# Two lanes instead of three for the indirect DMAs of a two-layer macaron kernel

## Chip, cores and metric

One Trainium2 chip, one core of it. The metric is the device time of one execution in microseconds (us); lower is better.

## What is computed

The reference is a stack of six residual blocks over 2048 rows of 128 numbers (8 sequences of 256): layer 0 is half an expert network, a gated attention, half an expert network again; layer 1 is the same with a linear attention in the middle. Cut to what matters:

```
x = L0_attn_x                                    # (8, 256, 128)
x = x + 0.5 * L0_ffn(layernorm(x), ...)
x = x + L0_attn(layernorm(x), ...)               # relu(q k / n)^2 v, gated
x = x + 0.5 * L0_ffn(layernorm(x), ...)
x = x + 0.5 * L1_ffn(layernorm(x), ...)
x = x + L1_attn(layernorm(x), ...)               # causal linear attention, 16 heads
x = x + 0.5 * L1_ffn(layernorm(x), ...)

def ffn(x):                                      # 8 experts, each row goes to its best 2
    xn = rms_norm(x) ; scores = xn @ w_router.T
    w, idx = top_2(scores)
    y_k = (u * silu(gate)) @ w_down[idx_k]       # u, gate = xn @ w_up[idx_k]
    return sum_k w_k * y_k + x
```

## The kernel before

The 2048 rows are four groups of 512 (`NB = 4`), each kept in SBUF as four tiles of 128 rows. There are four expert steps (`s` = 0 to 3, two in each layer), each of them over the four groups, so 16 pairs of step and group.

**How rows reach their experts.** The router gives every row two experts. VectorE works out for each of the 1024 (row, expert) pairs of a group its position in a DRAM buffer in which the rows of one expert stand together, each expert's part filled up to whole tiles of 128: 15 tiles a group. GpSimd then writes the rows there with indirect DMAs, 128 rows of 512 B at a time: 4 tiles x 2 experts = 8 DMAs, a *scatter* (`route` on GpSimd, line 504). SyncE loads the buffer back in rounds of four tiles (`load_rows`, line 387); TensorE transposes them and multiplies tile after tile with the weights of its expert, which SyncE loads by a number that it reads from memory (`load_up`). The results go to a second DRAM buffer, and 8 indirect DMAs fetch for every row its two results, a *gather* (`gather`, line 525; for the last pair of step and group `gather_early`, line 545, from a buffer that holds the first eight tiles, while the other seven are summed on TensorE by one-hot matrices). VectorE adds them to the row with their weights (`combine`, line 734), in two halves: the first waits for the first four DMAs of the gather, the second for the other four.

**What sets the order.** Every engine runs the same loop over slots, one for each of the 240 tiles (`SLOTS`) and some before and after. What an engine does in a slot is written down in tables (`COMBINE`, `ATTENTION`, `ROUTE`, `GATHER`, ...), as distances from the end of a pair of step and group. Between engines there are semaphores only. Each engine works in its order, so whoever waits holds back all that follows on the same engine. For the first rows of a pair SyncE stops in `load_rows` until the whole scatter has landed; behind it in its queue are the loads of expert weights and the stores of results. In `combine` VectorE stops until the half of the gather has landed; behind it are the products of the coming tiles.

**Lanes.** An indirect DMA may only be issued when an earlier one on the same lane has landed. `flight` holds for each lane the semaphore of its latest DMA and the value that tells of its landing; `lane_free` waits for it. With `LANES = 3` the eight DMAs of a batch use the lanes 0, 1, 2, 0, 1, 2, 0, 1, so each one waits for the one three before it (at a batch's start, for those of the batch before). Every scatter and every half of a gather has one semaphore for each lane, and `load_rows` and `combine` wait for all of them; `on_lane` counts how many DMAs of a range are on a lane.

```
def lane_free(k):
    if flight[k] is not None:
        pool.wait_ge(*flight[k])
```

In slots where the linear attention needs it, GpSimd also computes four products of keys and values (line 559), in order with its DMAs.

Of the kernel before, what the change touches and what calls it, by code (L numbers as in the profile page):

```python
# [22 lines left out]
P = 128  # L23
NT = 512
TB = NT // P
NB = 4
# [108 lines left out]


LANES = 3


def on_lane(k, first, n):  # L140

    return sum(at % LANES == k for at in range(first, first + n))
# [28 lines left out]
def macaron(nc, x, up0, down0, up1, down1a, down1b, router, norm, att0_w, att0_qk, att0_out, att0_cols,  # L171
            att1_w, att1_out, bias_rows, out):
    ctx = ExitStack()
    with ctx:
# [3 lines left out]
        def sem(name):  # L178
            return ctx.enter_context(nc.semaphore(name))
# [125 lines left out]
        scattered = [[sem(f"scattered{g}_{k}") for k in range(LANES)] for g in range(NG)]  # L305
        rows_loaded = [sem(f"rows_loaded{i}") for i in range(4)]
        y_stored = [sem(f"y_stored{i}") for i in range(4)]
        gathered = [[[sem(f"gathered{b}_{h}_{k}") for k in range(LANES)] for h in range(2)] for b in range(NB)]
# [53 lines left out]
        def _(sp):  # L362
# [86 lines left out]
        def _(pool):  # L449
# [34 lines left out]
            flight = [None] * LANES  # L484
# [6 lines left out]
            def route(s1, b, o, t):  # L491
# [3 lines left out]
                if last_of(s1, b) and 0 <= c < CH[g]:  # L495
                    if c == 0:
                        pool.wait_ge(pos_ready, gidx(s1, g))
                        if turns(s1, g) == 1:
                            pool.wait_ge(zero_stored[g], 16 * ((TILES[g] + 3) // 4))
                    for k2 in range(2):  # L500
                        at = 2 * c + k2
                        lane = at % LANES
                        lane_free(lane)
                        pool.indirect_dma_start(out=xg_d[g], out_offset=bass.IndirectOffsetOnAxis(ap=pos[g][:, at:at + 1], axis=0),  # L504
                                                in_=xs(Z, GROUPS[g][c // TB], c % TB * P, P), in_offset=None,
                                                bounds_check=TILES[g] * P - 1, oob_is_err=False).then_inc(scattered[g][lane], 16)
                        flight[lane] = (scattered[g][lane], 16 * (on_lane(lane, 0, 2 * CH[g]) * (turns(s1, g) - 1) + on_lane(lane, 0, at + 1)))

            def gather(s, b, o, t):
# [4 lines left out]
                if 0 <= c < TB:  # L514
# [6 lines left out]
                    for k2 in range(2):  # L521
                        at = 2 * i + k2
                        lane = (2 * c + k2) % LANES
                        lane_free(lane)
                        pool.indirect_dma_start(out=gath[b % 2][:, (TB * k2 + c) * P:(TB * k2 + c + 1) * P], out_offset=None,  # L525
                                                in_=y_d[g], in_offset=bass.IndirectOffsetOnAxis(ap=pos[g][:, at:at + 1], axis=0),
                                                bounds_check=TILES[g] * P - 1, oob_is_err=False).then_inc(gathered[b][c // 2][lane], 16)
                        flight[lane] = (gathered[b][c // 2][lane], 16 * (on_lane(lane, TB * (c // 2), TB) * s + on_lane(lane, TB * (c // 2), 2 * (c % 2) + k2 + 1)))

            def gather_early(c):  # L530
# [10 lines left out]
                for k2 in range(2):  # L541
                    at = 2 * c + k2
                    lane = at % LANES
                    lane_free(lane)
                    pool.indirect_dma_start(out=gath[b % 2][:, (TB * k2 + c) * P:(TB * k2 + c + 1) * P], out_offset=None,
                                            in_=early_d, in_offset=bass.IndirectOffsetOnAxis(ap=early_pos[:, at:at + 1], axis=0),
                                            bounds_check=(LATE + 1) * P - 1, oob_is_err=False).then_inc(gathered[b][c // 2][lane], 16)
                    flight[lane] = (gathered[b][c // 2][lane], 16 * (on_lane(lane, TB * (c // 2), TB) * s + on_lane(lane, TB * (c // 2), 2 * (c % 2) + k2 + 1)))
# [136 lines left out]
        def _(dve):  # L685
# [597 lines left out]
```

## Time and profile before

| | us |
|---|---|
| median of 3 runs | 736.26 |
| lowest and highest | 728.95, 741.62 |
| the profiled execution | 741.62 |
| its span | 739.9 |

The profile is of one execution. Its span is the time from the first to the last instruction of the program; times in the rows below count from the span's start. Engines: PE is TensorE (PEld its weight loads), DVE is VectorE, ACT is ScalarE, POOL is GpSimd, SPq is SyncE's queue of DMA issues. `L504` is line 504 of the kernel. "out<-in" names what an instruction writes and reads.

Busy time, as shares of the span: PE 84%, DVE 62%, POOL 38%, ACT 36%.

### The profile page before, as it was taken

Reading aid. Unit: us, or ns where it says so; the run is one execution under the profiler, and the core shown is the slowest. Engines: PE = TensorE matmul, PEld = TensorE weight load, DVE = VectorE, ACT = ScalarE, POOL = GpSimd, SP = SyncE. Lnnn points to the kernel's source line nnn. Section 1 sums busy time; section 2 is a strip of 40 time slices with the busy share of each in tenths; the row PEclk is TensorE's granted clock in tenths of the full one; section 3 lists DMA queues with packets and bytes.
Section 4 is the critical chain, followed back from the end, with each engine's and each line's share of the span. In section 5 each row is a group of like instructions: output and inputs, shape, how many; then the busy total and the mean of one; then the engine's idle time right before and its main releaser. Section 6 shows DMA issues by size and latency. Waiting matters only on the chain.

```text
span 739.9 us, 15773 instructions
## 1 busy us (share of the span) xinstructions
PE 620.9 (84%) x4590; PEld 567.5 (77%) x4590; DVE 456.0 (62%) x1649; ACT 264.9 (36%) x549; POOL 281.8 (38%) x327
## 2 busy tenths in 40 slices
PE   1688798987969888778888987989979979988977
PEld 1377778777768787777877987978868968877966
DVE  7765545827448257455445664967967969763445
ACT  2134342532514324333323344326326326323221
POOL 2444552160440613563514446044245147052314
PEclk9999999999998999989899999979969989999989
DMA  7388786645545457757656885645645645657752
GB/s 257 102 242 277 220 248 181 181 125 163 163 126 157 125 166 207 229 171 231 204 155 192 246 246 162 170 135 153 189 137 142 196 123 163 203 156 230 236 138 74
DMA packets 113271, 133.59 MB, mean 181 GB/s; under 512 B 10931, under 2 KB 76227, under 8 KB 112806
## 3 DMA queue, kind: packets, MB, share of 16 engines
q1 hardware_dynamic: 104998, 115.79, 53.9%
q0 software_dynamic: 8192, 16.79, 7.6%
q8 instruction: 42, 0.69, 0.4%
q14 instruction: 39, 0.32, 0.1%
HBM read 103.83 MB, written 28.71 MB: 179 GB/s over the span
## 4 chain that ended last, share of the span: by engine, by line
PE 50%; DVE 26%; issue 9%; DMA 6%; another core or an unknown queue 3%; ACT 3%; POOL 2%; POOLq 0%; DVEq 0%; SPq 0%
PE up_gate L1052 13%; PE up_gate L1045 10%; PE y L1006 8%; DVE hidden L698 4%; DVE x_res L745 3%; DMA rows_dram<-rms_out,rows_of 2%; PE side L1067 2%; PE y L1008 2%; PE side L1133 2%; DMA y_rows<-y_dram,rows_of 2%; PE side L1149 2%; PE side L1083 1%; DVE root_square L725 1%; DVE root_square L724 1%
## 5 line engine op out<-in xcount | busy, mean ns | idle before, releaser
L698 DVE TENSOR_TENSOR hidden<-up_gate,hidden 128x256 f32<-128x256 f32 (+1 forms) x240 | 115.5, 489 | 193.7 <-ACT hidden L593 79.1
L504 POOL DMA_INDIRECT rows_dram<-rms_out,rows_of x128 | 129.8, 1014 | 249.7 <-DVE rows_of L855 183.2
L1052 PE MATMUL up_gate<-rows_T,up 128*128 128x128 f32 x1440 | 196.6, 287 | 21.0 <-ACT rows_T L598 8.7
L1052 PEld LDWEIGHTS up_gate<-rows_T,up 128*128 128x128 f32 x1440 | 182.1, 200 | 30.0 <-issue 15.6
L525 POOL DMA_INDIRECT y_rows<-y_dram,rows_of x120 | 121.0, 1008 | 183.5 <-issue 119.3
L593 ACT ACTIVATE hidden<-up_gate 128x256 f32<-128x256 f32 (+1 forms) x240 | 103.9, 436 | 240.8 <-PE up_gate L1045 112.8
L1045 PE MATMUL up_gate<-rows_T,up 128*128 128x128 f32 x960 | 139.5, 291 | 13.4 <-issue 9.0
L1045 PEld LDWEIGHTS up_gate<-rows_T,up 128*128 128x128 f32 x960 | 126.4, 203 | 24.1 <-issue 22.1
L1006 PE MATMUL y<-down,hidden 128*128 x480 | 77.9, 287 | 16.7 <-DVE hidden L698 14.8
L1006 PEld LDWEIGHTS y<-down,hidden 128*128 128x128 f32 x480 | 67.1, 202 | 18.4 <-issue 18.4
L1006 PE MATMUL y<-down_a,hidden 128*128 x480 | 75.9, 282 | 0.0
L598 ACT ACTIVATE rows_T<-side,norm 128x512 f32<-128x512 f32 x64 | 42.3, 661 | 81.0 <-PE side L1067 41.2
L1006 PEld LDWEIGHTS y<-down_a,hidden 128*128 128x128 f32 x480 | 65.9, 199 | 0.0
L586 ACT ACTIVATE y_tile<-y 128x512 f32<-128x512 f32 x64 | 36.5, 570 | 48.9 <-PE y L1008 25.0
L1008 PE MATMUL y<-down_b,hidden 96*128 x240 | 48.0, 282 | 0.0
L1067 PE MATMUL side<-ident,rows 128*128 128x128 f32 x236 | 37.9, 282 | 8.0 <-DVE row_of L850 4.4
L1008 PEld LDWEIGHTS y<-down_b,hidden 96*128 96x128 f32 x240 | 37.9, 198 | 0.1
L1078 PE MATMUL side<-ident,rms_out 128*128 128x128 f32 x64 | 12.4, 326 | 29.4 <-DVE rms_out L730 22.6
L1067 PEld LDWEIGHTS side<-ident,rows 128*128 128x128 f32 x236 | 28.8, 146 | 9.3 <-issue 8.6
L1078 PEld LDWEIGHTS side<-ident,rms_out 128*128 128x128 f32 x64 | 8.5, 165 | 31.0 <-issue 16.2
L610 ACT ACTIVATE x_res<-x_res,b_skip_add,b_skip_mul 128x128 f32<-128x128 f32 x64 | 26.2, 482 | 8.7 <-issue 4.9
L745 DVE SCALAR_TENSOR_TENSOR x_res<-y_rows,w_first,x_res 128x128 f32<-128x128 f32 x64 | 24.1, 418 | 5.4 <-DMA y_rows<-y_early,early_rows_of 3.7
(195 smaller groups left out, 698.3 us busy)
## 6 DMA issues: line engine op xcount, KB each, us to landing
up<-in_up SPq DMA_DIRECT2D x120, 352.0 KB
up<-in_up SPq DMA_DIRECT2D x120, 256.0 KB
rows<-rows_dram SPq DMA_DIRECT2D x47, 256.0 KB
y_dram<-y_tile SPq DMA_DIRECT2D x45, 256.0 KB
rows_dram<-zeros SPq DMA_DIRECT2D x12, 256.0 KB, 3.3
rows<-rows_dram SPq DMA_DIRECT2D x16, 192.0 KB
y_dram<-y_tile SPq DMA_DIRECT2D x15, 192.0 KB
rows_dram<-rms_out,rows_of POOLq DMA_INDIRECT x128
```

Of the source, the lines that this page charges most:

```text
L504: pool.indirect_dma_start(out=xg_d[g], out_offset=bass.IndirectOffsetOnAxis(ap=pos[g][:, at:at + 1], axis=0), in_=xs(Z, GROUPS[g][c // TB] ...
L525: pool.indirect_dma_start(out=gath[b % 2][:, (TB * k2 + c) * P:(TB * k2 + c + 1) * P], out_offset=None, in_=y_d[g], in_offset=bass.Indirec ...
L586: act.activation(ysb[r % 4][:, 0:n * P], Y[r % 2][:, 0:n * P], ACT.Copy).then_inc(y_done, 1)
L593: act.activation(hid[n % 4][:, 0:w], src, ACT.Silu).then_inc(silu_done, 1)
L598: act.activation(xgT[r % 3][:, 0:n * P], S[2][:, 0:n * P], ACT.Copy, scale=wn[:, LAYER[s]:LAYER[s] + 1]).then_inc(s2_free, 1)
L698: dve.tensor_tensor(h, u, h, ALU.mult).then_inc(mult_done, 1)
L745: last = dve.scalar_tensor_tensor(xs(X, b, c * P, P), gath[b % 2][:, (TB * k2 + c) * P:(TB * k2 + c + 1) * P], wk[:, c:c + 1], xs(X, b, c ...
L1006: last = pe.matmul(y, hid[n % 4][:, c * P:(c + 1) * P], w, start=(c == 0), stop=(l == 0 and c == 1))
L1008: last = pe.matmul(y, hid[n % 4][0:96, 2 * P:3 * P], dn1b[:, bass.ds(v * P, P)], start=False, stop=True)
L1045: last = pe.matmul(U[q % 3][:, i * P:(i + 1) * P], upW[n % RING][:, at:at + P], rows_, start=True, stop=True)
L1052: last = pe.matmul(U[q % 3][:, c * P:(c + 1) * P], upW[n % RING][:, at + c * P:at + (c + 1) * P], rows_, start=True, stop=True)
L1067: last = pe.transpose(S[2][:, c * P:(c + 1) * P], xg[r % 4][:, c * P:(c + 1) * P], ident[:, :])
```

## The change

`LANES` and `on_lane` go, and every place that used them has two lanes again. The eight DMAs of a batch use the lanes 0, 1, 0, 1, ...: the lane is now the number of the expert choice (`k2`). The semaphores of scatters and gathers are two a group or half, not three, each with half of the DMAs. `load_rows` and `combine` wait for two. Which DMAs there are, their order, buffers and data are the same.

```diff
-LANES = 3
-
-def on_lane(k, first, n):
-    return sum(at % LANES == k for at in range(first, first + n))
...
-        scattered = [[sem(f"scattered{g}_{k}") for k in range(LANES)] for g in range(NG)]
+        scattered = [[sem(f"scattered{g}_{k}") for k in range(2)] for g in range(NG)]
...
-                for k in range(LANES):
-                    sp.wait_ge(scattered[g][k], 16 * on_lane(k, 0, 2 * CH[g]) * turns(s, g))
+                sp.wait_ge(scattered[g][0], 16 * CH[g] * turns(s, g))
+                sp.wait_ge(scattered[g][1], 16 * CH[g] * turns(s, g))
...
-            flight = [None] * LANES
+            flight = [None, None]
...
                     for k2 in range(2):
                         at = 2 * c + k2
-                        lane = at % LANES
-                        lane_free(lane)
+                        lane_free(k2)
                         pool.indirect_dma_start(out=xg_d[g], out_offset=bass.IndirectOffsetOnAxis(ap=pos[g][:, at:at + 1], axis=0),
...
-                                                bounds_check=TILES[g] * P - 1, oob_is_err=False).then_inc(scattered[g][lane], 16)
-                        flight[lane] = (scattered[g][lane], 16 * (on_lane(lane, 0, 2 * CH[g]) * (turns(s1, g) - 1) + on_lane(lane, 0, at + 1)))
+                                                bounds_check=TILES[g] * P - 1, oob_is_err=False).then_inc(scattered[g][k2], 16)
+                        flight[k2] = (scattered[g][k2], 16 * (CH[g] * (turns(s1, g) - 1) + c + 1))
...
-                    for k in range(LANES):
-                        dve.wait_ge(gathered[b][h][k], 16 * on_lane(k, TB * h, TB) * (s + 1))
+                    for k2 in range(2):
+                        dve.wait_ge(gathered[b][h][k2], 16 * 2 * (s + 1))
```

`gather` and `gather_early` change in the same way as the scatter shown.

## Rows read from the trace of the kernel before

**Rows 1.** The page's chain that ended last: shares of the span by engine.

```profile
PE 50%; DVE 26%; issue 9%; DMA 6%; another core or an unknown queue 3%; ACT 3%; POOL 2%; POOLq 0%; DVEq 0%; SPq 0%
```

**Rows 2.** Tiles of scatter and gather: duration ns min/median/max, first and last start us.

```profile
L504 POOL DMA_INDIRECT rows_dram<-rms_out,rows_of x128: 969/974/1445, 21.8 to 673.8; - x128
...
L525 POOL DMA_INDIRECT y_rows<-y_dram,rows_of x120: 994/1000/1110, 76.1 to 705.6; - x120
```

**Rows 3.** Timeline, last scatter: start us, us, instruction, [idle before, who ended it].

```profile
662.83 1.03 POOL L504 DMA_INDIRECT rows_dram<-rms_out,rows_of  x1 [1.76 <-DMA y_rows<-y_dram,rows_of]
...
664.17 1.00 POOL L504 DMA_INDIRECT rows_dram<-rms_out,rows_of  x1 [0.31 <-issue]
...
666.75 0.97 POOL L504 DMA_INDIRECT rows_dram<-rms_out,rows_of  x1 [0.30 <-issue]
...
668.72 0.97 POOL L504 DMA_INDIRECT rows_dram<-rms_out,rows_of  x1 [1.00 <-DMA rows_dram<-rms_out,rows_of]
```

**Rows 4.** List of waits of POOL: us in total, times, longest us.

```profile
POOL rows_dram L504 <- DMA rows_dram<-rms_out,rows_of: 20.0, 14, 3.1
POOL y_rows L525 <- DMA y_rows<-y_dram,rows_of: 18.7, 21, 3.6
...
POOL y_rows L525 <- DMA rows_dram<-rms_out,rows_of: 13.1, 6, 4.0
POOL rows_dram L504 <- DMA y_rows<-y_dram,rows_of: 7.7, 3, 3.2
```

**Rows 5.** Chain of waits in order of time: start us, us, what.

```profile
289.54 4.27 DMA rows_dram<-rms_out,rows_of
...
303.33 4.68 DMA y_rows<-y_dram,rows_of
...
668.72 4.29 DMA rows_dram<-rms_out,rows_of
...
673.78 5.27 DMA rows_dram<-rms_out,rows_of
...
731.24 2.91 DMA y_rows<-y_early,early_rows_of
...
734.25 0.05 DVEq L740
```

**Rows 6.** Timeline, first half of the combine at 308 us.

```profile
308.03 0.61 DVE L745 SCALAR_TENSOR_TENSOR x_res<-y_rows,w_first,x_res 128x128 f32<-128x128 f32 x2 [0.75 <-DMA y_rows<-y_dram,rows_of]
```

**Rows 7.** Timeline, 660 to 683 us.

```profile
660.07 1.00 POOL L525 DMA_INDIRECT y_rows<-y_dram,rows_of  x1 [0.30 <-issue]
...
679.10 0.38 SPq L395 DMA_DIRECT2D rows<-rows_dram  x1
...
682.17 0.66 PE L1067 MATMUL side<-ident,rows 128*128 128x128 f32 x4 [0.56 <-DMA rows<-rows_dram]
```

**Rows 8.** Timeline, end of the run.

```profile
732.51 2.94 PE L1196 MATMUL side<-y_tile,late_matrix 128*128 128x128 f32 x24 [0.58 <-issue]
734.34 0.61 DVE L745 SCALAR_TENSOR_TENSOR x_res<-y_rows,w_first,x_res 128x128 f32<-128x128 f32 x2 [3.67 <-DMA y_rows<-y_early,early_rows_of]
```

**Rows 9.** Timeline, 412 to 417 us.

```profile
412.41 1.11 POOL L525 DMA_INDIRECT y_rows<-y_dram,rows_of  x1 [2.07 <-DMA y_rows<-y_dram,rows_of]
...
416.86 0.61 DVE L745 SCALAR_TENSOR_TENSOR x_res<-y_rows,w_first,x_res 128x128 f32<-128x128 f32 x2 [0.95 <-DMA y_rows<-y_dram,rows_of]
```

**Rows 10.** Timeline, 86 to 91 us.

```profile
86.57 0.99 POOL L525 DMA_INDIRECT y_rows<-y_dram,rows_of  x1 [0.33 <-issue]
...
90.90 0.59 DVE L745 SCALAR_TENSOR_TENSOR x_res<-y_rows,w_first,x_res 128x128 f32<-128x128 f32 x2
```

**Rows 11.** Timeline, 456 to 462 us.

```profile
456.07 2.10 POOL L559 TENSOR_TENSOR attention<-attention 128x512 f32<-128x512 f32 x2
...
461.35 0.68 DVE L895 TENSOR_TENSOR kv_lo<-attention,kv_hi 128x512 fp32r<-128x512 f32 x1
```

**Rows 12.** Chain of waits: one of four such pieces.

```profile
209.81 6.34 another core or an unknown queue
```

More of the change, by code:

```diff
@@ L304, in macaron @@
         zero_stored = [sem(f"zero_stored{g}") for g in range(NG)]
-        scattered = [[sem(f"scattered{g}_{k}") for k in range(LANES)] for g in range(NG)]
+        scattered = [[sem(f"scattered{g}_{k}") for k in range(2)] for g in range(NG)]
         rows_loaded = [sem(f"rows_loaded{i}") for i in range(4)]
         y_stored = [sem(f"y_stored{i}") for i in range(4)]
-        gathered = [[[sem(f"gathered{b}_{h}_{k}") for k in range(LANES)] for h in range(2)] for b in range(NB)]
+        gathered = [[[sem(f"gathered{b}_{h}_{k}") for k in range(2)] for h in range(2)] for b in range(NB)]
         out_stored = sem("out_stored")
@@ L522, in gather @@
                         at = 2 * i + k2
-                        lane = (2 * c + k2) % LANES
-                        lane_free(lane)
+                        lane_free(k2)
                         pool.indirect_dma_start(out=gath[b % 2][:, (TB * k2 + c) * P:(TB * k2 + c + 1) * P], out_offset=None,
                                                 in_=y_d[g], in_offset=bass.IndirectOffsetOnAxis(ap=pos[g][:, at:at + 1], axis=0),
-                                                bounds_check=TILES[g] * P - 1, oob_is_err=False).then_inc(gathered[b][c // 2][lane], 16)
-                        flight[lane] = (gathered[b][c // 2][lane], 16 * (on_lane(lane, TB * (c // 2), TB) * s + on_lane(lane, TB * (c // 2), 2 * (c % 2) + k2 + 1)))
+                                                bounds_check=TILES[g] * P - 1, oob_is_err=False).then_inc(gathered[b][c // 2][k2], 16)
+                        flight[k2] = (gathered[b][c // 2][k2], 16 * (2 * s + c % 2 + 1))
             def gather_early(c):
@@ L542, in gather_early @@
                     at = 2 * c + k2
-                    lane = at % LANES
-                    lane_free(lane)
+                    lane_free(k2)
                     pool.indirect_dma_start(out=gath[b % 2][:, (TB * k2 + c) * P:(TB * k2 + c + 1) * P], out_offset=None,
                                             in_=early_d, in_offset=bass.IndirectOffsetOnAxis(ap=early_pos[:, at:at + 1], axis=0),
-                                            bounds_check=(LATE + 1) * P - 1, oob_is_err=False).then_inc(gathered[b][c // 2][lane], 16)
-                    flight[lane] = (gathered[b][c // 2][lane], 16 * (on_lane(lane, TB * (c // 2), TB) * s + on_lane(lane, TB * (c // 2), 2 * (c % 2) + k2 + 1)))
+                                            bounds_check=(LATE + 1) * P - 1, oob_is_err=False).then_inc(gathered[b][c // 2][k2], 16)
+                    flight[k2] = (gathered[b][c // 2][k2], 16 * (2 * s + c % 2 + 1))
             def attention(l, j, ka):
```

## Prediction

> **What bounds the kernel now.** I read the chain of waits first. The chain that ended last is half TensorE and a quarter VectorE [rows 1]: no single engine is full, and the end is set by an order of work written out slot by slot. GpSimd has little work, but its 256 indirect DMAs stand on that chain in three places. So the question is not what GpSimd is busy with but how long a batch of its DMAs takes from first issue to last landing, and who stands behind it.
>
> A batch is one block's scatter or gather: eight indirect DMAs in a row. There are 32 of them (16 scatters, 15 gathers, one gather from the early tensor). The forms of the two tiles show 0.97 us for a scatter and 1.00 us for a gather on GpSimd [rows 2], and the timeline of one batch shows what stands between them [rows 3]: from 662.83 to 664.17 is 1.34 us, from there to 666.75 two steps of 1.29 (issue time alone, 0.3 us of it between two DMAs), and the next, at 668.72, comes 0.7 us later than such a step, released by a DMA. That is the lane wait: the fifth DMA uses the lane of the second, issued at 664.17, so its round trip, from issue to the release of its lane, was 4.5 us. The fourth started 3.92 us after the first with no wait for it, so that first round trip was under 3.9.
>
> How much this costs now is in the list of waits: GpSimd waited 20.0 + 18.7 + 13.1 + 7.7 = 59.5 us for its own earlier indirect DMAs, in 44 places [rows 4]. Over 32 batches that is 1.9 us a batch, on top of seven steps of 1.3 us: 9.1 + 1.9 = 11.0 us from first to last issue.
>
> **What the change does, part by part.** It computes the same with the same 256 DMAs, the same buffers, the same order. It changes one thing in time: an indirect DMA now waits for the one two before it, not three before it.
>
> *Fewer waits per consumer.* A load of the first rows and a combine wait for two semaphores, not three. A met wait of this kind takes VectorE's sequencer 0.05 us [rows 5], and 32 half combines of the sixteen blocks' steps have one fewer each: at most -1.6 us. At least nothing, since the sequencer runs ahead of the engine wherever that is busy. I take 0.
>
> *The added wait.* What I need is the round trip of an indirect DMA. The chain of waits shows the ones that somebody waited for: 4.27, 4.68, 4.29, 5.27 and, for the last gather of all, 2.91 us [rows 5]. These are the long ones, since short ones were never waited for; those are below 3.9. I take 4.2 us, nearest to the two of 4.3. With two lanes a pair of DMAs then takes one round trip: 4.2 us for two, where two issues take 2.6. Eight DMAs: three round trips and one step, 3 x 4.2 + 1.3 = 13.9 us, against 11.0: **+2.9 us a batch**. The first four (the half for which the first combine waits): 4.2 + 1.3 = 5.5 against 3.9 and a share of the waits, some 4.1: +1.4. Bounds: at 2.9 us, 3 x 2.9 + 1.3 = 10.0, no loss (and no gain: the wait comes on top of the same issues, so nothing can start earlier by it); at 5.3 us, 17.2, +6.2 a batch, +2.5 a half.
>
> The Trainium skill, "DMA: Bandwidth & Descriptors", section "Anatomy of one DMA — SWDGE (gpsimd) path", gives a DMA issued from GpSimd a fixed 2.0 us plus its bytes over 436 GB/s; for 64 KB that is 2.15 us, an estimate by that page. By it two lanes would never be full at an issue every 1.3 us and this change would be worth nothing. The waits of rows 4, which exist with three lanes already, speak against it; it is the first rival below.
>
> Summed over all batches that would be 93 us of GpSimd time, but GpSimd is idle for most of the time between batches. Behind the waiting instruction on GpSimd stand the rest of the batch, the next batch and, in the second layer's attention, its four products. Behind a late scatter stands the SyncE queue at the load of the first rows, with the loads of the next experts' weights; behind a late gather stands VectorE in a combine, with the products of the experts, and two slots later TensorE. I went through the 32 batches and compared the last issue with the time at which the consumer arrived. These are late:
>
> 1. *286 to 308 us, [rows 6].* Scatter and gather run back to back here, on the chain; VectorE waited 0.75 us at 308.03 for the DMA of 303.33 [rows 5]. A batch and a half: 2.9 + 1.4 = +4.3.
> 2. *649 to 682 us, [rows 3, 7].* The gather (last issue 660.07) holds back the scatter (first issue 662.83), and SyncE issues the load of its rows at 679.10, when it has landed. TensorE starts on them at 682.17 after waiting for exactly that DMA. No slack: 2 x 2.9 = +5.8.
> 3. *The end, [rows 8].* The last gather releases the final combine at 734.34, 3.67 us waited; the sum of the late tiles, which the last addition also needs, is done on TensorE by 732.51 + 2.94 = 735.45, when the combine is about done too. Nothing hides the wait: +2.9.
> 4. *407 to 417 us, [rows 9].* The half combine at 416.86 waited 0.95 us; but its fourth DMA already started late (412.41, after 2.07 us of waiting). +1.3.
> 5. *76 to 91 us, [rows 10].* The last gather DMA starts at 86.57; at 4.2 us it is there at 90.8, and VectorE comes at 90.90. No slack, +2.9 for VectorE, which is dense there; TensorE gets back a little: +2.5.
> 6. *456 us, [rows 11].* The four attention products stand behind a scatter and a gather that are back to back, so the first (2.10 us for the first two, from 456.07) would start 4 to 5 us later. Between its end and VectorE's use of it at 461.35 lie some 4 us and a copy on ScalarE. +0.5.
>
> Everywhere else the last issue is 5 us or more ahead of its consumer, or the batch is spread by other work of GpSimd (the scatters at 507, 562 and 613 us): 0. Sum: 4.3 + 5.8 + 2.9 + 1.3 + 2.5 + 0.5 = **+17.3 us**.
>
> The profiled execution took 741.62 us (span 739.9 and 1.7 around it), the slowest of the three; the median is 736.26. 741.6 + 17.3 = 758.9 in a run like that one, and 736.3 + 17.3 = 753.6 at the median: I forecast **754 us**, 2.3% slower, just outside the 2% (14.7 us) that a measurement of this kernel can tell from no change.
>
> **The rivals.**
>
> *Hidden anyway.* If most round trips are near 2.9 to 3.5 us and only a few long, a batch grows by 0 to 3 x 3.5 + 1.3 - 11.0 = 0.8 us. Then the six places lose 0 to 1.3 each: 736 to 743 us, I say 739. For it: 212 of 256 DMAs are not seen to wait for a DMA. Against it: gaps of 0.5 to 2.3 us that the profile books as "issue" sit in the same places of a batch.
>
> *Not slower: the stalls go.* In four places the chain holds 4.4 to 6.3 us put down to an unknown queue (209.81, 354.02, 368.62 and 701.19; together 22.1 us) [rows 12], and each lies within a batch of indirect DMAs. If the third DMA in flight causes them, by crowding what the other engines and their transfers share, two lanes take them away: 736.3 + 17.3 - 22.1 = 731.5 us, and with a round trip at its low end as well (first rival) 736.3 + 3 - 22.1 = 717. It decides from the point where over 17 of the 22 us go. Against it: nothing in the trace says that two in flight would not do the same, and a batch that lasts longer also exposes more. The Trainium skill, same page, section "Latency and other measured facts", takes it as its best guess that fetching descriptors for GpSimd's DMAs makes some of the shared ports busier; it agrees in direction with this rival, and no row here shows the port.
>
> *The cascade.* Scatters and gathers run back to back in several stretches, and place 1 is the start of four in a row. At 5.3 us a round trip each adds 6.2, so places 1 to 6 become 8.7 + 12.4 + 6.2 + 2.5 + 5 + 4 = 38.8 us, and combines that now have 5 to 8 us in hand fall behind too: 775 us. For it: the two longest pieces on the chain are 4.68 and 5.27.
>
> **How the numbers follow.** My forecast (+12 to +26 us) 0.55; hidden 0.24; the cascade (+26 to +40) 0.15; the stalls go 0.06. The range takes in most of the first two and the lower half of the third: 739 to 772 us. Slower by over 2% (above 751 us): most of the forecast's 0.55, 0.42, and the cascade's 0.15, so 0.57; within 2%: the other 0.13, the 0.24 and half of the stalls' 0.06, so 0.39 when rounded; faster: 0.04.
>
> **What would show it.** Steps right: first to last issue of a batch near 14 us, DMA waits of GpSimd well over 100 us in more than 100 places; 1.6 us of idle time before every second DMA; the combine of the first half in place 1 waiting 3 us or more; SyncE's load of rows in place 2 some 30 + 6 us after the gather's first issue; the final combine's wait near 6.5 us. Wrong: batches of 10 to 11 us (then the round trip was mis-sized); or long batches, and TensorE's idle time in the six places unchanged (then something else was late there); or the pieces of rows 12 gone.

## The result, and the profile after

The changed kernel takes 763.37 us (median of 4 runs, 760.41 to 766.59), the kernel before 732.61 (median of 4, 727.80 to 741.62). The ratio is 1.041, 95% interval 1.034 to 1.049: slower. Here and below medians are of all runs, while ratios compare the mean of each kernel's fast runs (those within 1.5% of its fastest), so that a ratio can differ by over 1% from the quotient of two medians. The forecast was 754 us. The profiled execution of after took 760.59 us (span 758.9); that of before took 741.62, so from profile to profile it is only +19.0 us, where the medians say +30.8. That the two differ by 12 us is because the profiled run of before is the slowest of its four (727.80 to 741.62), while the runs of after lie closer together.

The page of after, the chain that ended last, shares of the span by engine:

```profile
DMA 32%; PE 26%; DVE 20%; issue 14%; POOL 5%; ACT 1%; SPq 1%; POOLq 0%; DVEq 0%
```

Against [rows 1] two things moved. DMA went from 6% to 32%: GpSimd's indirect DMAs are now the largest part of the chain. And "another core or an unknown queue", 3% before (24.7 us), isn't there any more. (24.7 us are six pieces of the chain: the four of [rows 12], 22.1 us, and two of 1.12 and 1.47.) TensorE's own work did not get longer: it is busy for 615.7 us in after and 620.9 in before, although the mean granted clock is 0.915 in after and 0.941 in before.

After, list of waits (us in total, times, longest); the POOL rows answer to [rows 4]:

```profile
POOL y_rows L515 <- DMA y_rows<-y_dram,rows_of: 91.4, 51, 5.2
POOL rows_dram L495 <- DMA rows_dram<-rms_out,rows_of: 75.6, 44, 4.3
...
POOL y_rows L515 <- DMA rows_dram<-rms_out,rows_of: 15.6, 10, 3.0
...
POOL rows_dram L495 <- DMA y_rows<-y_dram,rows_of: 4.2, 2, 2.7
```

With two small rows of the early gather (3.1 and 2.6 us) GpSimd waited 192.5 us in 111 places, before 59.5 in 44. By the sum of the prediction that is 9.1 + 192.5 / 32 = 15.1 us a batch, where 13.9 was forecast and 11.0 stood before. Read from the starts of all 32 batches it is 15.0 us in after and 11.1 in before.

One whole gather of after, timeline (start us, us, instruction, [idle before, who ended it]):

```profile
347.23 1.04 POOL L515 DMA_INDIRECT y_rows<-y_dram,rows_of  x1 [2.05 <-DMA rows_dram<-rms_out,rows_of]
349.40 1.01 POOL L515 DMA_INDIRECT y_rows<-y_dram,rows_of  x1 [1.12 <-DMA rows_dram<-rms_out,rows_of]
350.71 1.00 POOL L515 DMA_INDIRECT y_rows<-y_dram,rows_of  x1 [0.30 <-issue]
353.90 0.99 POOL L515 DMA_INDIRECT y_rows<-y_dram,rows_of  x1 [2.20 <-DMA y_rows<-y_dram,rows_of]
356.10 0.99 POOL L515 DMA_INDIRECT y_rows<-y_dram,rows_of  x1 [1.20 <-DMA y_rows<-y_dram,rows_of]
360.44 0.99 POOL L515 DMA_INDIRECT y_rows<-y_dram,rows_of  x1 [3.35 <-DMA y_rows<-y_dram,rows_of]
361.73 0.99 POOL L515 DMA_INDIRECT y_rows<-y_dram,rows_of  x1 [0.30 <-issue]
363.71 0.99 POOL L515 DMA_INDIRECT y_rows<-y_dram,rows_of  x1 [0.98 <-DMA y_rows<-y_dram,rows_of]
```

16.5 us from first to last issue. The pairs that were drawn in the prediction (wait, no wait, wait, no wait) are there only in part: six of these eight have waited about 1 us or more (0.98 to 3.35) for a DMA of their own batch or of the one before, and the fourth starts 6.7 us after the first, not 5.5. This gather had no waiting consumer in the prediction. In after it has one, the combine at 359.77. Five of the ten half combines of after that waited (timeline):

```profile
187.39 0.61 DVE L734 SCALAR_TENSOR_TENSOR x_res<-y_rows,w_first,x_res 128x128 f32<-128x128 f32 x2 [6.88 <-DMA y_rows<-y_dram,rows_of]
...
320.59 0.61 DVE L734 SCALAR_TENSOR_TENSOR x_res<-y_rows,w_first,x_res 128x128 f32<-128x128 f32 x2 [8.61 <-issue]
...
359.77 0.61 DVE L734 SCALAR_TENSOR_TENSOR x_res<-y_rows,w_first,x_res 128x128 f32<-128x128 f32 x2 [11.67 <-DMA y_rows<-y_dram,rows_of]
...
429.94 0.61 DVE L734 SCALAR_TENSOR_TENSOR x_res<-y_rows,w_first,x_res 128x128 f32<-128x128 f32 x2 [11.65 <-DMA y_rows<-y_dram,rows_of]
...
753.40 0.62 DVE L734 SCALAR_TENSOR_TENSOR x_res<-y_rows,w_first,x_res 128x128 f32<-128x128 f32 x2 [3.03 <-DMA y_rows<-y_early,early_rows_of]
```

The combines of after wait 59.7 us in ten places (48.1 + 8.6 + 3.0 by the list of waits), those of before 5.4 in three. And the attention products that stand behind a scatter and a gather ([rows 11]), in after:

```profile
476.54 4.14 POOL L548 TENSOR_TENSOR attention<-attention 128x512 f32<-128x512 f32 x4
477.64 0.63 ACT L640 ACTIVATE kv_hi<-attention 128x512 fp32r<-128x512 f32 x1 [11.35 <-POOL attention L548]
```

The most surprising line is one that is missing. The list of waits of before has rows that end in "remote": the semaphore that an engine waited for went up when the instruction that raises it had, by the trace, ended more than 1.5 us before. They are what the chain calls an unknown queue ([rows 12]). Before, three of the seven such rows:

```profile
ACT rows_T L598 <- remote: 34.0, 10, 6.1
...
ACT hidden L593 <- remote: 11.2, 5, 3.4
DVE hidden L698 <- remote: 9.3, 3, 4.4
```

With the other four that is 70.6 us of idle time of ScalarE and VectorE in 23 waits (not all of it on the chain). After has none. I call them *late signals* from here on.

All 23 are waits for TensorE: by the semaphores that the waiting lines wait for, what came late was each time the signal of a TensorE product. Of the 168 waits of before for ScalarE or VectorE whose signal is on record, none came more than 0.01 us after the end of its instruction. The largest but one, timeline of before:

```profile
700.44 0.60 PE L1067 MATMUL side<-ident,rows 128*128 128x128 f32 x4
...
700.88 1.50 PE L1052 MATMUL up_gate<-rows_T,up 128*128 128x128 f32 x12
...
707.26 0.69 ACT L598 ACTIVATE rows_T<-side,norm 128x512 f32<-128x512 f32 x1 [6.07 <-remote]
...
707.84 0.48 ACT L593 ACTIVATE hidden<-up_gate 128x384 f32<-128x384 f32 x1
```

These 16 products raise three semaphores. By the trace the products behind them end at 701.04, 701.71 and 702.38, 0.67 us apart; the semaphores rise at 707.24, 707.31 and 707.39, 0.08 us apart. So the products did not run slowly one after the other up to 707: something held back that they were done, and let it go at once. What it was the trace does not show. The sum of the "remote" rows can also be too low: where a signal is missing from the record, the profile books the wait as "issue".

So there were two terms of opposite sign, of which the prediction had put one at nothing. The experiments take them apart.

### The profile page after: what moved, and what is told of

It reads as the page before. It is cut to its first block, busy times and chain, and to the rows that moved or that the text cites. A ratio compares the mean times of both kernels' runs of the same rounds, so it can differ in the third digit from the quotient of the medians.

```text
span 758.9 us, 15696 instructions
## 1 busy us (share of the span) xinstructions
PE 615.7 (81%) x4590; PEld 568.3 (75%) x4590; DVE 456.4 (60%) x1649; ACT 266.7 (35%) x549; POOL 281.1 (37%) x327
## 4 chain that ended last, share of the span: by engine, by line
DMA 32%; PE 26%; DVE 20%; issue 14%; POOL 5%; ACT 1%; SPq 1%; POOLq 0%; DVEq 0%
DMA y_rows<-y_dram,rows_of 17%; DMA rows_dram<-rms_out,rows_of 12%; PE up_gate L1041 6%; PE up_gate L1034 5%; PE y L995 4%; POOL rows_dram L495 3%; DVE hidden L687 2%; DVE x_res L734 2%; POOL y_rows L515 2%; DMA y_rows<-y_early,early_rows_of 2%; PE side L1056 1%; DMA y_dram<-y_tile 1%; DVE kv_lo L884 1%; PE side L1138 1%; DVE attn_xT L936 1%
## 5 line engine op out<-in xcount | busy, mean ns | idle before, releaser
L1056 PE MATMUL side<-ident,rows 128*128 128x128 f32 x236 | 40.4, 295 | 41.8 <-DVE row_of L839 22.4
L1056 PEld LDWEIGHTS side<-ident,rows 128*128 128x128 f32 x236 | 30.5, 153 | 43.3 <-issue 31.5
L734 DVE SCALAR_TENSOR_TENSOR x_res<-y_rows,w_first,x_res 128x128 f32<-128x128 f32 x64 | 24.3, 421 | 59.7 <-DMA y_rows<-y_dram,rows_of 48.1
```

Of the source, the lines that this page charges most:

```text
L734: last = dve.scalar_tensor_tensor(xs(X, b, c * P, P), gath[b % 2][:, (TB * k2 + c) * P:(TB * k2 + c + 1) * P], wk[:, c:c + 1], xs(X, b, c ...
L1056: last = pe.transpose(S[2][:, c * P:(c + 1) * P], xg[r % 4][:, c * P:(c + 1) * P], ident[:, :])
```

## The experiments

All but the ones named otherwise start from the kernel before, three lanes with their semaphores, and add a wait for an earlier indirect DMA, so that they differ from it in nothing but waits of GpSimd. `recent` holds the semaphore and value of every indirect DMA so far:

```diff
-            def lane_free(k):
+            recent = []
+            def lane_free(k, tight):
                 if flight[k] is not None:
                     pool.wait_ge(*flight[k])
+                if tight and len(recent) >= 2:
+                    pool.wait_ge(*recent[-2])
```

The runs were made in three groups of four, each group beside its own runs of before; those had medians of 745.97, 730.88 and 751.15 us, so ratios, not times, are compared between groups.

| kernel | median us | ratio to before (95%) | late signals us | combines wait us | GpSimd waits for own DMAs us |
|---|---|---|---|---|---|
| before | 732.61 | 1 | 70.6 | 5.4 | 60.2 |
| after, two lanes | 763.37 | 1.041 (1.034–1.049) | 0 | 59.7 | 192.5 |
| four lanes | 822.74 | 1.106 (1.100–1.113) | 164.2 | 3.5 | 17.0 |
| scatters at two | 730.69 | 0.987 (0.981–0.993) | 15.9 | 27.1 | 125.7 |
| gathers at two | 738.23 | 0.986 (0.978–0.994) | 19.1 | 32.4 | 124.5 |
| one at a time | 1123.48 | 1.513 (1.503–1.523) | 0 | 300.2 | 643.7 |
| all at two | 766.11 | 1.054 (1.046–1.063) | 0 | 68.0 | 204.3 |
| bursts of four | 741.55 | 1.014 (1.004–1.024) | 60.9 | 15.4 | 136.9 |
| second half at two | 742.33 | 1.017 (1.008–1.026) | 6.4 | 46.6 | 156.7 |
| after, later combines | 762.23 | 1.047 (1.036–1.058) | 0 | 50.6 | 198.6 |
| at two where slack | 731.71 | 0.978 (0.968–0.988) | 47.9 | 10.9 | 96.5 |
| at two in the row | 754.63 | 0.992 (0.982–1.002) | 76.7 | 38.3 | 95.0 |
| half the DMAs | 664.29 | 0.893 (0.885–0.901) | 0 | 0 | 83.3 |
| scatters at two, again | 739.55 | 0.985 (0.974–0.997) | 18.0 | 29.3 | 133.4 |

The last three columns are sums over the rows of the list of waits of each kernel's one profiled execution, for the combines with those for which it names no releaser (60.2 for before has the early gather's one wait with the 59.5 of [rows 4]).

**Four lanes.** From after, back to before's code with another number:

```diff
-LANES = 3
+LANES = 4
```

> Four lanes: each indirect DMA waits for the one four before it; everything else as in the kernel before. Round-trip theory (a batch grows or shrinks by its waits, and only a batch with a waiting consumer costs): four issues take 5.2 us, more than nearly all round trips seen (4.3 to 5.3), so GpSimd's waits for its own DMAs fall from 59.5 us to under 15 us, and first to last issue of a batch from 11.0 to about 9.5 us; the run gets 2 to 7 us faster than the kernel before (ratio 0.990 to 0.997), less than the 27 to 31 us that the third lane was worth, since few consumers of the kernel before wait. Crowding theory (a DMA more in flight makes each slower and stalls other engines): waits fall little because round trips grow to over 5 us, and the time is equal or up to 10 us longer; the pieces of the chain that are put down to an unknown queue grow over 22 us. Serial theory (the DMAs are served one after the other, so that the lanes only move the waiting from issue to landing): the last landing of a batch comes no earlier, time equal to the kernel before.

Measured: 10.6% slower. GpSimd hardly waits any more (17.0 us), its batches are the shortest of all, and VectorE waits in one combine only, the last. Everything that the round-trip theory counts got better, and the time is 77 us longer. The chain of four lanes:

```profile
PE 48%; DVE 23%; another core or an unknown queue 12%; issue 10%; ACT 4%; DMA 1%; POOL 0%; POOLq 0%; DVEq 0%
```

11.8% of 821.4 us is some 97 us of late signals on the chain, in place of 24.7. The crowding theory said so in direction, but it had GpSimd's waits falling little, and they fell from 60.2 to 17.0 us. What grows is the delay of TensorE's signals to ScalarE and VectorE, which have nothing to do with the DMAs: all 40 late signals of this profile are again TensorE's. One such place, timeline:

```profile
182.85 1.91 PE L1045 MATMUL up_gate<-rows_T,up 128*128 128x128 f32 x8
...
184.55 0.93 PE L1006 MATMUL y<-down,hidden 128*128 x4
...
186.95 1.00 POOL L525 DMA_INDIRECT y_rows<-y_dram,rows_of  x1 [0.30 <-issue]
190.15 0.38 ACT L593 ACTIVATE hidden<-up_gate 128x256 f32<-128x256 f32 x1 [9.22 <-remote]
...
191.80 4.43 PE L1133 MATMUL side<-attention 128*128 128x256 f32 x11 [6.31 <-DVE attention L911]
```

TensorE ended its up and gate products at 184.76 by the model of the trace and issued nothing after 185.48; from then on it waited for VectorE. ScalarE, which waits for those products and for nothing else (`gate_done`), started at 190.15, 3.2 us after the eighth DMA of the gather was issued. The end of a TensorE row is an estimate of the profiler, as the Trainium skill says in "Perfetto Trace Analysis" ("Summary: the profiler window per engine type"); but for ScalarE to have started in time the last of these eight products (1.91 us together by the trace) would have had to end 5.4 us later than estimated.

**Scatters alone, gathers alone at two.** `lane_free(lane, True)` at the scatters and `False` at the gathers, and the other way round.

> Three lanes with their semaphores as in the kernel before, but every scatter DMA waits as well for the indirect DMA two before it; gathers wait for the one three before. Round-trip theory with slack as it was read from the trace: of the six places, the scatter's share is place 1 (half of it, 2 to 3 us), place 2 (half, 3 us), place 6 (half): 6 to 9 us longer than the kernel before (ratio about 1.01). Rival, GpSimd's own total time counts (128 of the 256 DMAs get the wait): half of the 31 us, 15 us, equal to the run in which only gathers wait. Rival, the price is in the number of semaphores, not in the wait: no change at all.

> The counterpart: every gather DMA (the early ones too) waits as well for the indirect DMA two before it, scatters keep three lanes. The trace of the changed kernel shows ten combines that wait for a gather, up to 11.7 us (359.8 and 429.9 us), but only one load of rows whose scatter was late. Round-trip theory: gathers carry most of the loss, 18 to 24 us longer than the kernel before (ratio 1.025 to 1.033), two to three times the run with scatters alone. Rival, GpSimd's total time counts: 15 us, as with scatters alone. Rival, both needed (a scatter and a gather back to back, so that only the two delays together use up the slack): this run and the scatters' run together give clearly less than 31 us.

Measured: both 1.3 to 1.4% faster than before, which no line of either expectation had, and together very far from the changed kernel's +4.1%. The one rival that foresaw a strong interaction (both needed, so that only the two delays together use up the slack) is right as far as the waits go: 27.1 and 32.4 us of waiting combines, 59.7 with both. What nobody counted is the gain. Of the late signals over 1 us, all six of the kernel with scatters at two come while a gather is in flight, and six of the seven of the other one while a scatter is (the seventh, 1.4 us at 170 us, comes at the start of a gather right behind a scatter). The batches that are held at two have practically none in these two profiles. The list of waits of "scatters at two":

```profile
ACT rows_T L604 <- remote: 5.9, 3, 3.6
ACT hidden L599 <- remote: 5.8, 4, 3.3
DVE x_res L925 <- remote: 4.2, 1, 4.2
```

**One at a time.** `recent[-1]` in place of `recent[-2]`, at every indirect DMA.

> Every indirect DMA waits for the one before it, so each start-to-start distance within a batch is one round trip, seen directly and without any other indirect DMA in flight. Round-trip theory: 4.2 us without help from others in flight, so first to last issue of a batch 7 x 4.2 = 29 us, 18 us more than before; the slack of 5 to 8 us that most batches have is gone everywhere, and the time grows by 120 to 350 us (32 batches x 18 us less what little slack there is, with scatter and gather of a pair both on the path in most blocks). Crowding theory: alone in flight a round trip is much shorter, 2.5 to 3 us, a batch 18 to 21 us, and no piece of the chain is put down to an unknown queue. If pieces of 4 to 6 us on an unknown queue remain, they don't come from several indirect DMAs in flight.

Measured: the round trip seen directly. List of waits of this kernel:

```profile
POOL y_rows L529 <- DMA y_rows<-y_dram,rows_of: 286.1, 103, 5.4
POOL rows_dram L507 <- DMA rows_dram<-rms_out,rows_of: 284.2, 108, 6.2
```

286.1 / 103 = 2.78 us of waiting and 1.01 us of issue (121.4 us for 120 by the page) are 3.79 us from start to start for a gather, and 2.63 + 1.00 = 3.63 for a scatter. The prediction took 4.2, from the ones that were waited for; alone in flight it is 3.7. With two in flight it is more: in after, the DMAs from the third of a batch on that waited for the one two before started 4.6 us after that one on average (96 of them; 4.50, 5.39 and 6.54 us in the gather shown above). No late signal in 1117 us. The Trainium skill's fixed 2.0 us for a DMA of GpSimd ("DMA: Bandwidth & Descriptors", "Anatomy of one DMA — SWDGE (gpsimd) path"), an estimate of 2.15 us with 64 KB by its formula, ends with the landing. This profile has that time too: 2.3 us for a scatter and 2.6 for a gather in the median, a little above the formula; another 0.8 us pass from the landing to the start of the DMA that waited for it. The time, +51%, is 378 us, above the 120 to 350 expected; the combines alone wait 300.2 us.

**All at two.** The wait at all indirect DMAs: the changed kernel's order with before's semaphores.

> Three semaphores a batch as in the kernel before, but all indirect DMAs wait as well for the one two before them: the changed kernel's order of DMAs with the semaphores of before. New theory (two terms of opposite sign: the time that the other engines lose to late signals while three or more indirect DMAs are in flight, 22 us on the chain with three lanes and 97 us with four; and the waits for batches that take longer, which only add up when scatters and gathers are both held back): like the changed kernel, ratio to before 1.03 to 1.05, no piece of the chain on an unknown queue, combines waiting 50 us or more. Rival, the changed kernel's loss is in its two semaphores or their counts and not in the wait for the DMA two before: between 0.97 and 1.00, as with scatters alone or gathers alone.

Measured: as the new theory has it, ratio 1.054 (a little above the 1.05 expected), no late signal, combines waiting 68.0 us. The number of semaphores, which the prediction had put at 0 to -1.6 us, plays no part that shows. And the interaction stands: with scatters and gathers both held the loss is there, with either alone there is a gain.

**Bursts of four.** Four lanes, and the first of every four (`tight` where `c % 2 == 0 and k2 == 0`) waits for the one right before it:

```diff
-LANES = 3
+LANES = 4
-                if tight and len(recent) >= 2:
-                    pool.wait_ge(*recent[-2])
+                if tight and len(recent) >= 1:
+                    pool.wait_ge(*recent[-1])
```

> Four lanes, but the first of every four indirect DMAs waits for the one right before it: four back to back, then none until they have landed. Rival A, the number in flight at a time does the harm: stalls as with four lanes (50 to 100 us on an unknown queue), 5 to 10% slower than before. Rival B, harm comes from a long unbroken row of them (a backlog that builds up over a batch and ends with its last landing): the pauses clear it, no or few pieces on an unknown queue (under 10 us); a batch takes 5.2 + 3.8 - 1.3 + 3.9 = 11.6 us from first to last issue, its first half no later than with three lanes, so the time is 2 to 3% shorter than before (ratio 0.97 to 0.98) and shorter than with scatters or gathers alone at two.

Measured: neither in full. One half batch of it, timeline:

```profile
170.22 1.00 POOL L529 DMA_INDIRECT y_rows<-y_dram,rows_of  x1 [0.30 <-issue]
174.55 0.99 POOL L529 DMA_INDIRECT y_rows<-y_dram,rows_of  x1 [3.34 <-DMA y_rows<-y_dram,rows_of]
```

The pause is there (3.34 us before the fifth DMA), a batch takes 12.7 us on average from first to last issue, and 60.9 us of late signals are there as well, nearly as many as with three lanes. So a pause every fourth DMA doesn't clear them, which speaks against a backlog that needs a whole batch. But it isn't 5 to 10% slower either, and unbroken rows of four in flight are much worse (164.2 us). 27 of the 28 late signals end between the fourth DMA of a burst and the next one.

**Second half at two.** `tight` where `c >= 2`.

> Three lanes; only the fifth to eighth DMA of each batch wait as well for the DMA two before. First half of a batch as early as before, last issue 1.5 us later (12.5 us). If stalls come from a backlog that builds up over a batch, this breaks it where it is largest: under 10 us on an unknown queue, little new waiting in combines of the first half, ratio 0.97 to 0.985. If three in flight at any moment are enough for a stall, half of the 22 us remain and the ratio is 0.99 to 1.01.

Measured: late signals down to 6.4 us in three places, and still 1.7% slower than before: the combines wait 46.6 us. This kernel still has three DMAs in flight in the first half of every batch. If three at any moment were enough, about half of the late signals would remain; under a tenth does (6.4 of 70.6 us). Before itself agrees: 21 of its 23 late signals come after the fifth or a later DMA of a batch, none before the fourth. So it is not the number in flight alone that matters, but also how long three or more stay in flight without a break. The expectation had the second half of a batch as the place where a delay costs least. Its own combine waits for it (second halves, 20.1 us), and so does the next batch where it stands right behind (first halves, 26.6 us); a batch takes 14.1 us, not 12.5.

**Later combines.** The changed kernel, with

```diff
-COMBINE = (((8, 10),),
-           ((11, 16),),
-           ((7, 13),),
+COMBINE = (((10, 11),),
+           ((14, 16),),
+           ((10, 13),),
```

> The changed kernel (two lanes), with the first half combine two or three slots later in the first three expert steps (10, 14 and 10 in place of 8, 11 and 7), nothing else. Theory: the changed kernel loses its time because VectorE stands in the combines (60 us in ten places) with the products of the coming tiles behind it; later combines let those products go first, so the waits of the first-half combines fall from 41 us in six places to under 10 us, and 10 to 25 us of the 31 us come back (ratio to before 1.00 to 1.03). Rival, what is late is the rows themselves (attention and the next routing are on the path, not the products): no gain, or a loss of a few us, since everything after the combine starts later.

Measured: the waits of the first halves fall from 35.1 us (five places; the 41 in six of the expectation are not in the profile of after) to 12.6, but those of the second halves rise from 24.6 to 38.0, and the time is the same (762.23 against 763.37). The gain of the theory did not come, as the rival has it. As VectorE still stands in combines for 50.6 us, this run alone doesn't prove that the products behind it cost nothing. Reading the chain of after in the stretch of the longest waits shows what is (start us, us, what):

```profile
344.20 4.41 DMA rows_dram<-rms_out,rows_of
...
350.71 4.63 DMA y_rows<-y_dram,rows_of
...
356.10 4.22 DMA y_rows<-y_dram,rows_of
...
360.44 0.99 POOL y_rows L515
...
363.71 0.68 POOL y_rows L515
...
365.19 1.02 POOL rows_dram L495
```

Between 340 and 368 us the chain holds no instruction of TensorE or VectorE at all: it goes from one indirect DMA to the next, over the end of the gather into the next scatter. GpSimd's queue has become the engine that bounds this stretch, and moving its consumers did not change the time.

**At two where slack is, at two in the row.** `tight` for chosen batches only. In the first, never for both of a scatter and the gather behind it except in one pair:

```diff
+ scatter: tight = (s1, b) in ((0, 3), (1, 0), (1, 2))
+ gather:  tight = (s, b) in ((0, 1), (0, 3), (1, 0), (2, 2), (2, 3), (3, 0))
```

> Three lanes; only those batches wait for the DMA two before that had no waiting consumer in the changed kernel, and never a scatter and the gather right behind it except in one pair: scatters of (step 0, group 3), (1, 0), (1, 2), gathers of (0, 1), (0, 3), (1, 0), (2, 2), (2, 3), (3, 0). Two-term theory: idle time of other engines ended by a late signal (70.6 us in all in the profile of before) vanishes within these nine batches, which held 3.2 + 2.4 + 6.4 + 3.2 = 15 us of it, and stays in the others; almost no new wait of a combine (under 3 us); ratio to before 0.985 to 0.995, under 0.4% of which a measurement here can hardly tell. Rival (late signals wander: taken away in one batch they come in the next): the sum stays near 60 to 70 us and the ratio at 1.00.

> The counterpart: only the eight batches that stand back to back from 286 to 419 us (scatters (1, 3), (2, 0), (2, 1), (2, 2), gathers (1, 1), (1, 2), (1, 3), (2, 0)) wait for the DMA two before. Theory: here the changed kernel's combines wait 8.6, 11.7 and 11.7 us, against 0.75 and 0.95 before; this run shows three first-half combines with 8 to 12 us, no late signal between 286 and 419 us (before: 31 us of idle time in eleven places there), and is 8 to 20 us longer than before (ratio 1.01 to 1.03): half or more of the whole 31 us in 8 of 31 batches. If the six places of the prediction had the right sizes, the row costs 4.3 + 1.3 = 6 us and the late signals give 10 back: ratio 0.99 to 1.00.

Measured, the first: 0.978 of before (0.968 to 0.988), faster than both kernels (whether by 2% the interval leaves open), and the gain is larger than expected. No late signal over 1 us falls into one of the nine batches. Waits of ScalarE and VectorE on late signals while scatter (1, 2) or gathers (0, 3) and (1, 0) were in flight, first before (204 to 266 us):

```profile
DVE x_res L919 <- remote: 6.4, 1, 6.4
ACT rows_T L598 <- remote: 5.6, 2, 3.2
```

and in this kernel (206 to 271 us):

```profile
ACT hidden L599 <- remote: 0.3, 1, 0.3
```

The sum is 47.9 us, 22.7 less than before, which speaks against the rival (they wander to the next batch), but the next kernel shows how much one such sum is worth.

The second, the eight batches back to back. List of waits from 286 to 445 us, before:

```profile
ACT rows_T L598 <- remote: 15.5, 4, 5.3
DVE hidden L698 <- remote: 9.3, 3, 4.4
ACT hidden L593 <- remote: 4.0, 2, 3.1
ACT y_tile L586 <- remote: 2.5, 1, 2.5
DVE scores L793 <- remote: 1.9, 1, 1.9
DVE x_res L745 <- DMA y_rows<-y_dram,rows_of: 1.7, 2, 0.9
```

and with these eight batches at two:

```profile
DVE x_res L751 <- DMA y_rows<-y_dram,rows_of: 35.2, 4, 14.7
```

33.2 us of late signals went and 33.5 us of waiting combines came. From the first scatter of the row to the combine that ends it, before takes 416.86 - 285.35 = 131.5 us, this kernel 437.84 - 298.19 = 139.7, after 429.94 - 291.31 = 138.6. So the row alone gives 7 to 8 us of after's 19 (profile to profile). The whole kernel came out at 0.992 (0.982 to 1.002). That is in the range expected if the six places had the right sizes (0.99 to 1.00), but by the waits they had not: 11.7, 8.5 and 14.7 us, near the 8 to 12 of the other theory. The medians, 754.63 and 751.15, have the ratio 1.005, so the whole time can't tell the two apart. Outside the row this kernel had 76.7 us of late signals, where before had 70.6 - 33.2 = 37.4 in the same batches with the same code. Either they did wander there, or the sum moves that much from one execution to the next; the runs don't tell which. So the 22.7 us less of the kernel before this one are not proof against the rival. What all these profiles share is that batches held at two have no late signal over 1.4 us.

**Half the DMAs.** This kernel leaves out part of the computation, as its expectation says.

> Leaves out part of the computation: only the first choice of each row is scattered and gathered (128 of the 256 indirect DMAs, four in a batch, two lanes), and the combine adds the first choice's rows twice, so that VectorE's work stays. A batch is half as long (5.5 to 6 us), so nobody should wait for one, and two in flight cause no late signals. It measures the time of this program without either term. Two-term theory: before = floor + late signals + few waits, changed = floor + waits; with 22 us of late signals on the chain and 4 to 9 us of waits the floor is 25 to 30 us under before, 700 to 710 us, ratio 0.96 to 0.97, and the changed kernel's waits are then worth 50 to 60 us. Rival (late signals cost nothing on balance, since the wait is caught up elsewhere): floor near the kernel before, ratio 0.99 to 1.00.

Measured: 664.29 us, 0.893. Nobody waits for a gather, no late signal, as said; but the floor is 36 us lower than the lowest expected value, so the two terms don't explain all that the indirect DMAs cost. By the page TensorE is busy for 590.4 us here and 620.9 in before, at a mean granted clock of 0.976 and 0.941, so some of the 87 us can be TensorE's own 30.5. How the 87 us split stays open; batches half as long also bring every load of rows forward, and that was not tried alone.

**Scatters at two, again.**

> The kernel with scatters alone held at two, once more, beside other runs of the kernel before: it was 1.3% faster than before on a chip on which before took 746 us, and the later runs of before took 731. If its gain is the late signals that go (whose number differs from chip to chip and run to run), it takes 728 to 735 us again and shows little gain where before is near 731 (ratio 0.995 to 1.005), with a spread over its own runs under half of that of before. If the gain is a property of the order, the ratio is 0.987 again.

Measured: 739.55 us, 0.985, beside runs of before at 751.15. As before took 751 us in this group, the run could not show what the gain is where before is near 731. The interval (0.974 to 0.997) lies below 1: where it was run, it gains.

## Why the prediction came out as it did

The time lay in the range and slower by over 2% was the likeliest outcome, but the sum held two errors that partly cancelled, so that the number owes as much to luck as to its steps:

- **Fewer waits per consumer, 0.** Right as far as it shows: with the semaphores of before and the same order the time is the same (766 and 763 us).
- **The round trip, 4.2 us.** Too short: 3.6 to 3.8 alone, but 4.6 with two in flight. The form of the sum was right: 3 x 4.6 + 1.3 = 15.1 us from first to last issue, and the batches of after took 15.0 on average, where 13.9 was forecast. Against the 11.1 of before that is +3.9 a batch, not +2.9. And it leaves out that a batch behind another begins with the lanes still taken.
- **Place 1, +4.3.** The combine waited 8.61 us, before 0.75: +7.9. More than "3 us or more".
- **Place 2, +5.8.** Right: SyncE's load of rows came 35.0 us after the gather's first issue (702.26 - 667.28), 29.8 before. +5.2.
- **The end, +2.9.** Missed: the final combine waited 3.03 us, not near 6.5. The gather before it had already held VectorE for 2.07 and 4.08 us; what was late was late before.
- **Place 4, +1.3.** Mis-sized by far: 11.65 us, before 0.95, +10.7. It ends the row of eight batches.
- **Place 5, +2.5.** 4.32 us and 1.13 in the half before it: +5.4.
- **Place 6, +0.5.** Mis-sized by far: ScalarE waited 11.35 us for the products.
- **"Everywhere else the last issue is 5 us or more ahead of its consumer: 0."** This is the step that failed. The combines at 187, 236 and 360 us waited 6.88, 6.29 and 11.67. I gave each batch its own +2.9 and compared it with slack that was read one batch at a time. Where scatters and gathers follow each other without a pause each starts late by all that the ones before it lost; over eight batches that is several times the slack of any one. (At 187 and 236 us the row is a scatter and a gather, at 360 it is the long one.) The cascade was a rival, at 0.15, with the right mechanism and a too high round trip; it needs no 5.3 us, 4.6 do.
- **The stalls, 0 of 22 us.** The other step that failed. They go when the third DMA in flight goes, all of them. The rival had the place, the price and the right trigger, and got 0.06 on the argument that nothing said that two would not do the same. Its verdict (faster) was still wrong, since it let them go against a loss of 17 us.

The waits that the prediction named or should have named add up to 54.3 us more in combines and 11 us in the attention products, the late signals to 70.6 us less, and idle time of different engines overlaps, so these sums are not the +19.0 us. On the chain alone: -24.7 us of late signals; so, if each of these was a us of the kernel's time, +43.7 us for all else, where 17.3 were forecast. That is an estimate from one profile of each kernel; it is nearer to the 38.8 us of the cascade.

## What to carry to other kernels

In this kernel the number of indirect DMAs in flight has an optimum, and the price on either side is of a different kind: too few and the queue of GpSimd becomes the bound where batches stand back to back, too many and TensorE's signals come late, which no row of GpSimd shows. Look for waits that end in an unknown releaser, see whether they lie inside batches of indirect DMAs, and limit the flight only in the batches whose consumer is far off. When you price a longer batch, walk the queue in order and carry the delay along; slack read batch by batch is used up once, by the first.

## What the runs showed of the hardware that was not expected

- With three or more indirect DMAs of GpSimd in flight, ScalarE and VectorE wait up to 7.2 us (three lanes) and 10.9 us (four) for TensorE's semaphores, although the products had, by the trace, long ended: 0 us with one or two in flight in five kernels (after, all at two, one at a time, later combines, half the DMAs), 70.6 with three, 164.2 with four. Signals of ScalarE and VectorE are not late (at most 0.01 us in both). Held at two in some batches only, the signals are late in the others only, but for 1.4 us in one place. The time with three or more in flight without a break counts as well as the number: 6.4 us where only the first half of each batch has three. What in the chip holds TensorE's signals back was not found, nor how far their sum differs between executions of one kernel.
- The time of before is uneven: within a group its slowest run is 2.6 to 4.1% above its fastest (11 to 17 runs), with all indirect DMAs at two it is 0.4 to 1.2% (four runs each of all at two, after, later combines). Late signals alone don't explain that: four lanes, with the most of them, spread by 1.0% over six runs.
- An indirect DMA of 128 rows of 512 B, alone in flight, takes 3.6 (scatter) to 3.8 us (gather) from its start to the start of the next one that waits for it, of which 1.0 us is GpSimd's own; with two in flight 4.6 us.
